# Softmax attention: row sums by GpSimd and VectorE, and o multiplied by turned reciprocals

**Profile.** How to read it: one execution, slowest core, us unless ns; L and a number is a source line. 1 busy time by engine, 2 the same in 40 slices (tenths; PEclk the granted TensorE clock), 3 DMA queues, 4 the chain that set the end, 5 groups by cost and what they waited for, 6 DMA issues and landing times. The chain is left out here.

```text
span 3171.3 us, 40727 instructions
## 1 busy us (share of the span) xinstructions
PE 2376.5 (75%) x12620; PEld 1572.2 (50%) x12621; DVE 1358.7 (43%) x3512; ACT 1107.3 (35%) x4005; POOL 987.6 (31%) x1053
## 2 busy tenths in 40 slices
PE   2899968970999499998995999972198956434397
PEld 1677744540555266675663666631155633333254
DVE  1566656650111355552223777745500123444433
ACT  0666651110333187781222666720022212000032
POOL 1666643213111144440001333330123312444300
PEclk9899989995999799999998999975599977555599
DMA  5000000005111200000002000002123332111101
GB/s 150 14 15 15 1 24 1 0 0 217 35 39 39 90 15 15 8 1 29 0 0 60 8 14 8 1 0 107 76 79 87 82 85 69 53 53 53 49 0 53
DMA packets 83777, 130.24 MB, mean 41 GB/s; under 512 B 13069, under 2 KB 63024, under 8 KB 80049
## 3 DMA queue, kind: packets, MB, share of 16 engines
q1 hardware_dynamic: 73792, 111.45, 10.9%
q0 software_dynamic: 9552, 16.95, 2.3%
q10 hardware_dynamic: 288, 0.00, 0.0%
HBM read 97.81 MB, written 31.48 MB: 41 GB/s over the span
## 5 line engine op out<-in xcount | busy, mean ns | idle before, releaser
L571 ACT ACTIVATE a_p<-a_s_ps,a_negm 128x128 f32<-128x128 f32 x1536 | 539.3, 387 | 0.3 <-DVE a_negm L434 0.3
L348 POOL TENSOR_TENSOR a_p<-a_p,a_rec 128x512 f32<-128x512 f32 x384 | 391.6, 1041 | 438.4 <-DVE a_rec L438 438.4
L571 ACT ACTIVATION_READ_ACCUMULATOR a_p<-a_s_ps,a_negm 128x1 f32 x1536 | 349.4, 227 | 0.0
L434 DVE TENSOR_REDUCE a_negm<-a_s_ps 128x4 f32<-128x512 f32 x384 | 253.0, 687 | 123.2 <-PE a_s_ps L696 118.8
L160 PE MATMUL f_h_ps<-f_xT,f_w 128*128 128x512 f32 x512 | 226.3, 600 | 8.5 <-ACT f_xT L130 4.7
L612 PE MATMUL a_oy_ps<-a_pT,a_vp 128*32 128x128 f32 x3072 | 204.3, 276 | 27.6 <-DVE x_sb L511 27.6
L696 PE MATMUL a_s_ps<-a_kM,a_qT 32*128 32x256 f32 x1536 | 220.2, 404 | 2.3 <-ACT a_p L571 1.4
L707 PE MATMUL a_pT_ps<-c_ident,a_p 128*128 128x128 f32 x1536 | 206.2, 275 | 4.5 <-POOL a_p L348 4.2
L707 PEld LDWEIGHTS a_pT_ps<-c_ident,a_p 128*128 128x128 f32 x1536 | 177.5, 141 | 50.7 <-issue 26.1
L612 PEld LDWEIGHTS a_oy_ps<-a_pT,a_vp 128*32 128x32 f32 x3072 | 153.5, 109 | 63.0 <-DVE x_sb L511 37.5
L137 ACT ACTIVATE f_h<-f_h_ps,f_b 128x512 f32<-128x512 f32 (+1 forms) x128 | 88.0, 688 | 256.4 <-PE f_h_ps L160 256.4
(11 more groups left out here) (339 smaller groups left out, 4363.5 us busy)
## 6 DMA issues: line engine op xcount, KB each, us to landing
ce_w<-in_f_w SPq DMA_DIRECT2D x16, 1024.0 KB, 7.8
a_cT<-in_ctxT SPq DMA_DIRECT2D x16, 512.0 KB, 4.0
ga_nm<-neg_max_dram SPq DMA_DIRECT2D x32, 256.0 KB, 3.2
slot_rows<-pad SPq DMA_DIRECT2D x13, 387.0 KB, 9.7
ro_xs<-slot_rows SPq DMA_DIRECT2D x39, 129.0 KB, 2.0
rows_dram<-rows SPq DMA_DIRECT2D x4, 1056.0 KB, 12.0
x_sb<-in_x SPq DMA_DIRECT2D x4, 1024.0 KB, 12.0
ro_wg<-in_f_gate SPq DMA_DIRECT2D x1, 4096.0 KB, 12.7
```

The source lines that it names most:

```text
L348: G_.tensor_tensor(p[:, n % 3, k, :, :], p[:, n % 3, k, :, :], rec[:, n % 3, k, :].unsqueeze(2).to_broadcast([P, 4, S]), ALU.mult).then_in ...
L434: V.tensor_reduce(negm[:, n % 3, k, :], s_ps[:, i, :, :], AX.X, ALU.max, negate=True).then_inc(s["negm"], 1)
L571: e = nc.scalar.activation(p[:, n % 3, k, a, :], s_ps[:, 2 * h + k, a, :], ACT.Exp, bias=negm[:, n % 3, k, a:a + 1], accum_out=ssum[:, n % ...
```

**Old kernel.**

| what | value |
|---|---|
| median of 3 runs (lowest, highest) | 3175.55 us (3175.04, 3179.61) |
| the profiled execution's own time, and its span | 3172.94 us, 3171.3 us |
| busy: PE, PEld | 2376.5 us (75%), 1572.2 us (50%) |
| busy: DVE, ACT, POOL | 1358.7 us (43%), 1107.3 us (35%), 987.6 us (31%) |
| P multiplied by the reciprocals, L348 POOL, x384 | 391.6 us busy, 1041 ns each |
| exponentials, L571 ACT, x1536 | 539.3 us busy, 387 ns each |
| weighing, L612 PE into oy_ps, x3072 | 204.3 us busy, idle before 27.6 us, released by DVE x_sb L511 |

**Computes.**

```python
def attention(x, ctx, Wq, Wk, Wv, Wo, bq, bk, bv, bo):   # bias-free in layer 2
    q, k, v = heads(layernorm(x) @ Wq + bq), heads(ctx @ Wk + bk), heads(ctx @ Wv + bv)
    scores = einsum('bhqd,bhkd->bhqk', q, k) / 4          # layer 0: rope(q), rope(k); layer 2: + bias
    p = softmax(scores, axis=-1)
    o = einsum('bhqk,bhkd->bqhd', p, v).reshape(B, S, 256)
    return o @ Wo + bo
# x = x + tanh(g_xattn[layer]) * attention(...); then a feed-forward part, not touched
```

**Patch.** The exponentials no longer sum the rows. GpSimd adds the two halves of each row of P (fold), VectorE sums what is left (sums), and after an item's second half takes the reciprocals, each written 16 times, once for each column of its head. TensorE transposes them (rec_turn) into the place of y in the bank oy_ps. ScalarE copies o out of PSUM (o_out), and VectorE multiplies o by the turned reciprocals into oT. P goes into its transposes as the exponentials leave it. The copies of turned P are shared out anew by dve_turns: the first tile of a half goes to VectorE in a1 and in the even halves of a0, otherwise to ScalarE.

```diff
@@ -249,10 +249,12 @@
         kM = sb("kM", [P, 2, KD, 2, CT * P])
         vp = sb("vp", [P, 2, CT, H // 2, 4, HD])
         negm = sb("negm", [P, 3, 2, 4])
-        ssum = sb("ssum", [P, 3, 2, 4])
-        rec = sb("rec", [P, 3, 2, 4])
+        folded = sb("folded", [P, 2, 2, 4, S // 2])
+        ssum = sb("ssum", [P, 2, H])
+        rec = sb("rec", [P, 2, H, HD])
         p = sb("p", [P, 3, 2, 4, S])
         pT = sb("pT", [P, 2, 2, 4, P])
+        o_sb = sb("o_sb", [P, KD, P])
         oT = sb("oT", [P, KD, P])
         s_ps = ps("s_ps", [P, 4, 4, S])
         pT_ps = ps("pT_ps", [P, 2, 4, P])
@@ -260,9 +262,10 @@
         a_ps = ps("a_ps", [P, 512])
         o_ps = oy_ps[:, 0:D].rearrange("p (j t) -> p j t", j=KD)
         y_ps = oy_ps[:, D:2 * D]
+        rT_ps = y_ps.rearrange("p (j t) -> p j t", j=KD)
         s = named_semaphores(nc, ctx, phase, "weights tables ctx_in0 ctx_in1 zeros pair consts bias_row stats means var_eps rstd xn xb "
                              "unit k_act k_dve v_act x_act x_dve q_act t_dve t_pool turned_act turned_dve "
         ctx_in = (s["ctx_in0"], s["ctx_in1"])
         n_tables = (2 if rope else 0) + (3 if biases else 0) + (2 if rel is not None else 0)
 
@@ -291,6 +294,10 @@
         def norms_at(n):
             ch, place = (n + 10) // 8, (n + 10) % 8
             return (ch, (2 * place, 2 * place + 1)) if 1 <= ch < NCH and place < 2 else (ch, ())
+
+        def dve_turns(n):
+
+            return rel is None and (not rope or n % 2 == 0)
 
         @block.sync
         def _(sp):
@@ -342,11 +349,11 @@
                 pool.wait_ge(s["t_pool"], 2 * t + 1)
                 G_.tensor_tensor(rc[:, t % 2, :, :], rc[:, t % 2, :, :], rb[:, :, :], ALU.add).then_inc(s["t_pool"], 1)
 
-            def normalise(n):
-                pool.wait_ge(s["rec"], n + 1)
-                for k in range(2):
-                    G_.tensor_tensor(p[:, n % 3, k, :, :], p[:, n % 3, k, :, :],
-                                     rec[:, n % 3, k, :].unsqueeze(2).to_broadcast([P, 4, S]), ALU.mult).then_inc(s["pn"], 1)
+            def fold(n):
+                pool.wait_ge(s["prob"], 2 * n + 2)
+                if n >= 2:
+                    pool.wait_ge(s["ssum"], n - 1)
+                G_.tensor_tensor(folded[:, n % 2, :, :, :], p[:, n % 3, :, :, 0:S // 2], p[:, n % 3, :, :, S // 2:S], ALU.add).then_inc(s["folded"], 1)
 
             G_.memset(vp[:, :, :, :, :, :].rearrange("p a t h f d -> p (a t h f d)"), 0.0).then_inc(s["zeros"], 1)
             rstd_of(0)
@@ -355,7 +362,7 @@
                     rotate(t)
             for n in range(-4, NHALF + 1):
                 if 0 <= n - 1 < NHALF:
-                    normalise(n - 1)
+                    fold(n - 1)
                 ch, places = stats_at(n - 1)
                 if places and places[0] == 2:
                     rstd_of(ch)
@@ -433,15 +440,24 @@
                         dve.wait_ge(s["biased"], 2 * n + k + 1)
                     V.tensor_reduce(negm[:, n % 3, k, :], s_ps[:, i, :, :], AX.X, ALU.max, negate=True).then_inc(s["negm"], 1)
 
-            def reciprocals(n):
-                dve.wait_ge(s["prob"], 2 * n + 2)
-                V.reciprocal(rec[:, n % 3, :, :], ssum[:, n % 3, :, :]).then_inc(s["rec"], 1)
+            def sums(n):
+                t, h = n // 2, n % 2
+                dve.wait_ge(s["folded"], n + 1)
+                if h == 0 and t >= 2:
+                    dve.wait_ge(s["rec"], t - 1)
+                V.tensor_reduce(ssum[:, t % 2, :].rearrange("p (j i e) -> p i j e", j=KD, e=2)[:, 2 * h:2 * h + 2],
+                                folded[:, n % 2, :, :, :].rearrange("p i (j e) s -> p i j e s", j=KD), AX.X, ALU.add).then_inc(s["ssum"], 1)
+                if h == 1:
+                    dve.wait_ge(s["ssum"], n + 1)
+                    if t >= 2:
+                        dve.wait_ge(s["rT_ps"], t - 1)
+                    V.reciprocal(rec[:, t % 2, :, :], ssum[:, t % 2, :].unsqueeze(2).to_broadcast([P, H, HD])).then_inc(s["rec"], 1)
 
             def pT_out(n):
                 dve.wait_ge(s["pT_ps"], 2 * n + 1)
                 if n >= 2:
                     dve.wait_ge(s["o_ps"], n - 1)
-                V.tensor_copy(pT[:, n % 2, 0, :, :], pT_ps[:, 0, :, :]).then_inc(s["pT_dve"], 1)
+                V.tensor_copy(pT[:, n % 2, 0, :, :], pT_ps[:, 0, :, :]).then_inc(s["pT0"], 1)
 
             for t in range(CT):
                 stats(t)
@@ -490,15 +506,11 @@
             for u in order:
                 work(0, u)
             for n in range(-4, NHALF + 3):
-                if 0 <= n - 1 < NHALF:
-                    reciprocals(n - 1)
                 t = (n - 4) // 2
                 due = n % 2 == 0 and 0 <= t < B
                 if due:
-                    dve.wait_ge(s["o_ps"], 2 * t + 2)
-                    if t:
-                        dve.wait_ge(s["y_ps"], t + yb)
-                    V.tensor_copy(oT[:, :, :], o_ps).then_inc(s["oT"], 1)
+                    dve.wait_ge(s["o_sb"], t + 1)
+                    V.tensor_tensor(oT[:, :, :], o_sb[:, :, :], rT_ps, ALU.mult).then_inc(s["oT"], 1)
                 if 0 <= n + 1 < NHALF:
                     shift(n + 1)
                 ch, units = units_at(n)
@@ -510,8 +522,10 @@
                         dve.wait_ge(s["xb"], t + 1)
                     V.scalar_tensor_tensor(out=x[:, t, :], in0=y_ps, scalar=gate, in1=x[:, t, :],
                                            op0=ALU.mult, op1=ALU.add).then_inc(s["x_new"], 1)
+                if 0 <= n - 1 < NHALF and dve_turns(n - 1):
+                    pT_out(n - 1)
                 if 0 <= n - 1 < NHALF:
-                    pT_out(n - 1)
+                    sums(n - 1)
                 for u in units[1:]:
                     work(ch, u)
                 ch, places = stats_at(n)
@@ -561,22 +575,32 @@
                 nc.scalar.activation(qT[:, ch % 2, :, cols], turn[:, 0], ACT.Copy, scale=HD ** -0.5)
                 nc.scalar.activation(kM[:, ch % 2, :, 0, cols], turn[:, 1], ACT.Copy, scale=pair_mask[:, 0:1]).then_inc(s["turned_act"], 1)
 
+            def o_out(t):
+                act.wait_ge(s["rT_ps"], t + 1)
+                if t:
+                    act.wait_ge(s["oT"], t)
+                copy(o_sb[:, :, :], o_ps).then_inc(s["o_sb"], 1)
+
             def exponents(n):
                 h = n % 2
                 for k in range(2):
                     act.wait_ge(s["negm"], 2 * n + k + 1)
                     if n >= 3 and k == 0:
                         act.wait_ge(s["pT_ps"], 2 * n - 4)
+                        act.wait_ge(s["folded"], n - 2)
                     for a in range(4):
                         e = nc.scalar.activation(p[:, n % 3, k, a, :], s_ps[:, 2 * h + k, a, :], ACT.Exp,
-                                                 bias=negm[:, n % 3, k, a:a + 1], accum_out=ssum[:, n % 3, k, a:a + 1])
+                                                 bias=negm[:, n % 3, k, a:a + 1])
                     e.then_inc(s["prob"], 1)
 
             def pT_out(n):
-                act.wait_ge(s["pT_ps"], 2 * n + 2)
                 if n >= 2:
                     act.wait_ge(s["o_ps"], n - 1)
-                copy(pT[:, n % 2, 1, :, :], pT_ps[:, 1, :, :]).then_inc(s["pT_act"], 1)
+                if not dve_turns(n):
+                    act.wait_ge(s["pT_ps"], 2 * n + 1)
+                    copy(pT[:, n % 2, 0, :, :], pT_ps[:, 0, :, :]).then_inc(s["pT0"], 1)
+                act.wait_ge(s["pT_ps"], 2 * n + 2)
+                copy(pT[:, n % 2, 1, :, :], pT_ps[:, 1, :, :]).then_inc(s["pT1"], 1)
 
             def work(ch, u):
                 if u[0] == "k":
@@ -597,6 +621,9 @@
                 work(0, u)
             for n in range(-4, NHALF + 3):
                 ch, units = units_at(n)
+                t = (n - 4) // 2
+                if n % 2 == 0 and 0 <= t < B:
+                    o_out(t)
                 if 0 <= n < NHALF:
                     exponents(n)
                 for u in units[:1]:
@@ -700,9 +727,9 @@
 
             def p_turn(n):
                 for k in range(2):
-                    pe.wait_ge(s["pn"], 2 * n + k + 1)
+                    pe.wait_ge(s["prob"], 2 * n + k + 1)
                     if n >= 1:
-                        pe.wait_ge(s["pT_dve"] if k == 0 else s["pT_act"], n)
+                        pe.wait_ge(s["pT0"] if k == 0 else s["pT1"], n)
                     for a in range(4):
                         last = nc.tensor.transpose(pT_ps[:, k, a, :], p[:, n % 3, k, a, :], ident[:, :])
                     last.then_inc(s["pT_ps"], 1)
@@ -714,8 +741,8 @@
                     pe.wait_ge(s["x_new"], t)
                 if t % CT == 0 and h == 0:
                     pe.wait_ge(s["v_act"], 2 * ch + 2)
-                pe.wait_ge(s["pT_dve"], n + 1)
-                pe.wait_ge(s["pT_act"], n + 1)
+                pe.wait_ge(s["pT0"], n + 1)
+                pe.wait_ge(s["pT1"], n + 1)
                 for j in range(KD):
                     for e in range(2):
```

(11 more changed lines are left out.)

**Predicted.** TensorE was taken to bound each of the three attentions, busy 295 of 320, 290 of 300 and 324 of 340 us. Transposes, extra leg and waits given back made 3175.5 + 26 + 32 - 15 = 3218 us, range 3178 to 3256.

**Outcome.** The edit cost 0.87% of the run time.

The change takes 3205.78 us (median of 4 runs, 3197.93 to 3207.71) against 3176.32 us for the kernel before, measured beside it: a ratio of 1.0087, 95% interval 1.0068 to 1.0105, slower by 0.9%. The medians lie 29 us apart, and the ratio makes it 28 us. The profiled execution took 3207.71 us, its span 3206.0 us.

What follows compares the result with a forecast made beforehand.

Steps and rivals of the forecast that it cites:

- TensorE bounds the attentions, and what leaves GpSimd and ScalarE is worth little: In the three softmax attentions TensorE hardly waits for GpSimd or ScalarE; P's transposes waited 4.2 us for GpSimd.
- gave back 15 us: Whole kernel: the 4 us of waits for GpSimd, and about 11 us of other waits and shorter drains, an estimate.
- The other way that it named: Attentions: ScalarE and GpSimd cause TensorE's waits, almost all 51 us go, longer leg hidden: 3150 us; faster by over 0.2%: 0.17.
- The transposes cost 26 us: On TensorE, two 128x128 transposes of reciprocals for each of 3 x 32 batch items, 0.134 us each, add 26 us.
- The extra leg over ScalarE shows in half of the items, 32 us: On o's way to the output projection, copy and hand-off of 0.67 us show in half of 96 items: 32 us.
- Row sums and wide reciprocals on VectorE cost nothing, having a step of slack: On VectorE, beside the pT copies, row sums and wide reciprocals have a step of slack and are charged nothing.

**Why the prediction was right, and where its terms were off.**

The prediction was 3218 us, in a range of 3178 to 3256; 3205.8 us was measured. **The main cause is TensorE, which sets the pace of the three attentions: the change gives it two more 128x128 transposes for each of 96 batch items, and leaving out these alone, with the way of o kept as long, brought the kernel from 1.0087 to 1.0035 of the time before, 16.5 of the 28 us, and made the three attentions 20.8 us shorter.** The rest of the loss is a balance of smaller terms.

- *TensorE bounds the attentions, and what leaves GpSimd and ScalarE is worth little.* Right. With the row sums of the exponentials, the reciprocals and GpSimd's multiply of P taken out, and nothing put in, the kernel took 0.9959 of the time, 13 us less (9.3 us in the attentions). The prediction gave back 15 us. The other way that it named, in which almost all of 51 us of TensorE's idle time would go, is ruled out by the same run.
- *The transposes cost 26 us.* Right in kind, and too high by the times: 16.5 us by them (9 to 24 by the intervals), 21 us by the attentions' length. The time for one item was put too low: 0.27 us at 0.134 each, from the mean of larger groups, while in the trace the pair, a group of its own, holds TensorE for 0.37 us. But part of it fills time in which TensorE would have waited for oT: 22.7 us of such waits without the turns, 9.1 with them.
- *The extra leg over ScalarE shows in half of the items, 32 us.* This step failed in its size. Without turns, the kernel with ScalarE's copy took 1.0035 and the one without it 1.0004: 10 us, and only 2 us in the attentions of the two traces. VectorE stood idle for the copy in 33 of the 96 items, but TensorE's waits for oT were 22.7 us with the copy and 21.0 us without it. In one step of the first attention the weight load for the output projection starts 1.06 us after the scores, both in the kernel before and in the changed one: the copy fits behind the scores.
- *Row sums and wide reciprocals on VectorE cost nothing, having a step of slack.* This step failed. They and GpSimd's folds are what lies between the kernel with the old work only taken out (0.9959) and the kernel with all of the new work but turns and copy (1.0004): 0.45%, 14 us (15 us in the attentions, 11.4 of them in the second one, 319.8 to 331.2 us). In the first and third attention the difference also holds the new sharing of the copies of turned P, in the second it does not. In both kernels VectorE reads o from PSUM right after the weighing. TensorE's waits for oT are 10.4 us with the old work only taken out and 21.0 us with the new work in: in a step looked at, VectorE did a copy of P and a sum when o was ready, and took it 1.07 us after the next scores had begun. The wide reciprocals take 1.75 us each. Taking 16 instead of 256 and copying them gave back 4 us by the times, less than the interval, and 5 us in the attentions, only 1.7 of them in the second, so the greater part seems to lie with the folds and sums. No run has them alone.

The sum that was forecast, 26 + 32 + 0 - 15 = 43 us, became 16.5 + 10 + 14 - 13 = 27.5 us, in ratios: +0.52, +0.31, +0.45, -0.41%, together 0.87%. In the lengths of the attentions it is 20.8 + 2.1 + 15.2 - 9.3 = 28.8 us. Each timed term is a difference of two ratios with intervals of 0.12 to 0.19% on each side, from up to three occasions. By the times alone the order of turns, VectorE's and GpSimd's new work, and the copy (16.5, 14 and 10 us) is not certain; the traces, one execution each, put the turns first and the copy last. That the forecast came so near was partly luck: the leg was put some 22 us too high, and the new work on VectorE and GpSimd 14 us too low.

One trial nearly led astray. With the turns left out and both factors of the multiply in SBUF the kernel still took 1.0076. In the first attention the multiply had become slower (740 ns at the median instead of 421), as it ran beside GpSimd's instructions there, and that attention took 383.2 us. With one factor in PSUM it took 366.6 us, and the other two attentions were the same in both trials. Read attention by attention, the first trial already showed a gain from leaving out the turns: 11.8 us in the second and third.

**What to carry to other kernels.**

Work moved off engines that the bound engine hardly waits for is worth what it waits for them, here 0.4% for over 700 us of busy time, and even a small thing that goes onto the bound engine in exchange is paid, less the waits that it fills: here 16.5 to 21 of some 36 us. Before giving a follower engine new work, look at what it must deliver in the same step: VectorE had idle time on average, but in its order of work the sum stood ahead of oT. When a part is taken out to price it, keep the operands of the instructions around it in the same memories, and look at each stage by itself.

**What the runs showed of the hardware.**

- A VectorE multiply of 128x256 with one input in PSUM takes 0.42 us. With both in SBUF, started while GpSimd adds from SBUF, it took up to 1.40 us and ended 0.28 us after GpSimd. By the Trainium skill, "SBUF — State Buffer", section "SBUF: two separate sides", VectorE with two SBUF inputs and GpSimd reading SBUF lock a shared pair of ports against each other for a whole instruction. The trace agrees with that: 1392 ns beside a fold, 404 to 426 ns in a2. In six steps of a1 it was GpSimd that stood back: its add to x took 1.17 us there, against a median of 0.73, and the multiply 0.42.
- A VectorE reciprocal costs by the element: 253 ns for 16 per partition and 1753 for 256, 6.25 ns each, while the multiplies of rope grow by about 1.1 ns each (0.41 us for 256, 0.69 for 512). By the Trainium skill, "VectorE: DVE Perf Modes", section "First, the fixed hardware budget", a reciprocal is an iterated division with a repeat count of 8. The trace shows some six times the price of a multiply, and not the count.
- The 1536 accumulator reads had 349 us of busy time, but overlap the next exponential. Eight exponentials with them run from 301.19 to 304.09 us, 2.90 us; without them they take 2.17 us. That is 0.73 us for eight, 140 us over 192 half items, and not 349. From the timeline before, the first and last of the eight:

```profile
301.19 0.37 ACT L571 ACTIVATE a_p<-a_s_ps,a_negm 128x128 f32<-128x128 f32 x1
...
303.83 0.26 ACT L571 ACTIVATION_READ_ACCUMULATOR a_p<-a_s_ps,a_negm 128x1 f32 x1
```
